# The FP6 division of the normalised rows on ScalarE, as 32 small activations a group

### What is the reference?

```python
# x: (8, 2048, 512) f32, H = 16 heads of d = 32
def attn(x):
    q, k, v = (silu(causal_conv1d(x @ W, c_w, c_b)) for each of q, k, v)   # 4 taps
    q = l2norm(q) / sqrt(d);  k = l2norm(k);  gate = x @ Wg;  beta = sigmoid(x @ Wb)
    # per token: err = (v - k S) * beta;  S += k err^T;  o = q S
    o = rmsnorm(o) * nw * silu(gate)
    return o @ Wo

def mx_quantize(t):                    # blocks of 32 along a row
    scales = max(max(abs(block)) / 7.5, 1e-30)
    q = nearest_on_fp6_grid(block / scales)
    return q, scales

def ffn(x):
    xd, wd = (q * scales for q, scales in (mx_quantize(x), mx_quantize(weight)))
    return xd @ wd.T + bias

x = x + layernorm(attn(layernorm(x)))
x = x + layernorm(ffn(layernorm(x)))
```

### Which lines change?

The two divisions of a group, one for each half of 128 rows, leave GpSimd's list. ScalarE does them in slots 7 and 8 of the same body: 16 activations a half, one for each block of 32 columns, each with its block's inverse scale as a column operand. The next step is signalled after the sixteenth. What is computed stays the same, and so does the division on VectorE after the eighth body.

```diff
@@ ScalarE, new @@
+            def divide_rows(g, n):
+
+                s = quant_made[n]
+                act.wait_ge(s.sem, s.after(g, 3))
+                for b in range(D // C):
+                    part = z_q[:, n, C * b:C * b + C]
+                    last = act.activation(part, part, ACT.Copy, scale=inv_scale[:, n, b:b + 1])
+                last.then_inc(s.sem, 1)
@@ ScalarE, in the body, after front_part and tail_part of the slot @@
+                        if (end or weight_half) and 3 * c + n in (7, 8):
+                            divide_rows(g3, 3 * c + n - 7)
                         if (end or weight_half) and 3 * c + n == 14:
                             move_d(g3, 0)
                             move_d(g3, 1)
@@ GpSimd, in the body @@
                 if finish:
                     for n in halves:
                         make_rstd("lnf", g4, n)
-                if end or weight_half:
-                    for n in halves:
-                        divide_by_scale(pool, g3, n)
                 if tail:
                     for n in halves:
                         scale_o(pool, g2, n)
```

### Where does the old version spend its time?

How to read it: one execution, slowest core, us unless ns; L and a number is a source line. 1 busy time by engine, 2 the same in 40 slices (tenths; PEclk the granted TensorE clock), 3 DMA queues, 4 the chain that set the end, 5 groups by cost and what they waited for, 6 DMA issues and landing times.

```text
span 728.5 us, 32897 instructions; the slowest of 8 cores (721.3 to 728.5 us)
## 1 busy us (share of the span) xinstructions
PE 574.2 (79%) x14459; PEld 395.8 (54%) x14459; DVE 585.5 (80%) x1294; ACT 300.7 (41%) x741; POOL 359.4 (49%) x467
## 2 busy tenths in 40 slices
PE   1368546978898799898988898989898997589445
PEld 0254335656665686477656755766567654465122
DVE  1666996799789979998999899979997899823673
ACT  2255303442544273347433644355435543324132
POOL 3004523261456366547674667557755774612342
PEclk9987666878889699999999999999999999569787
DMA  6700000011001000000020002000100010001001
GB/s 184 209 1 2 30 0 2 4 52 43 3 4 62 3 4 5 31 4 4 4 90 3 3 4 90 3 4 5 60 3 3 4 62 3 3 4 61 29 29 58
DMA packets 10461, 21.29 MB, mean 29 GB/s; under 512 B 976, under 2 KB 976, under 8 KB 10320
## 3 DMA queue, kind: packets, MB, share of 16 engines
q1 hardware_dynamic: 10320, 19.20, 8.3%
HBM read 15.01 MB, written 4.19 MB: 26 GB/s over the span
## 4 chain that ended last, share of the span: by engine, by line
DVE 55%; PE 25%; issue 9%; ACT 6%; POOL 3%; DMA 1%; SPq 0%; DVEq 0%; POOLq 0%; ACTq 0%
DVE inv L1090 13%; DVE outer L1086 11%; DVE acc L999 9%; PE bank L496 5%; PE bank L497 4%; PE bank L498 4%; PE bank L531 2%; PE bank L607 2%; DVE inv L1070 2%; PE chain_ps L543 2%; DVE inv_t L1096 2%; PE bank L589 2%; DVE grid_q L928 1%; DVE k_tok L1056 1%; DVE w_part L951 1%
## 5 line engine op out<-in xcount | busy, mean ns | idle before, releaser
L999 DVE SCALAR_TENSOR_TENSOR acc<-raw,params,acc 128x256 f32<-128x256 f32 x288 | 141.6, 546 | 19.4 <-ACT acc L708 19.3
L1090 DVE TENSOR_TENSOR inv<-inv,outer 128x30 f32<-128x30 f32 (+14 forms) x240 | 103.4, 431 | 7.5
L1086 DVE TENSOR_TENSOR outer<-inv 128x30 f32<-128x30 f32 (+14 forms) x240 | 88.5, 369 | 6.8
L607 PE MATMUL bank<-w_f,late_rows 128*128 128x512 f32 x128 | 68.4, 669 | 9.7 <-ACT gate L733 9.3
L589 PE MATMUL bank<-w_o,o_gated 128*128 128x512 f32 x128 | 64.9, 634 | 10.4 <-issue 10.4
L743 ACT ACTIVATE u_sb<-chain_ps 128x128 f32<-128x128 f32 x64 | 17.8, 279 | 118.1 <-PE chain_ps L543 118.0
L531 PE MATMUL bank<-kq 32*32 32x64 f32 x2048 | 57.7, 229 | 6.5 <-issue 6.4
L1364 POOL TENSOR_TENSOR o_rstd<-o_var,minus_half 128x16 f32<-128x16 f32 x16 | 48.3, 3031 | 28.8 <-DVE o_var L1112 28.8
L739 ACT ACTIVATE rhs<-chain_ps 128x128 f32<-128x128 f32 x64 | 17.7, 277 | 91.9 <-PE chain_ps L543 91.7
L531 PEld LDWEIGHTS bank<-kq 32*32 32x32 f32 x2048 | 36.7, 109 | 31.5 <-issue 30.8
L543 PE MATMUL chain_ps<-rhs,inv_t 32*32 32x32 f32 x2048 | 31.5, 201 | 25.0 <-DVE inv_t L1101 22.4
(11 more groups left out here) (178 smaller groups left out, 1602.5 us busy)
## 6 DMA issues: line engine op xcount, KB each, us to landing
x_in<-in_x_dram SPq DMA_DIRECT2D x8, 512.0 KB, 4.1
late_rows<-in_x_dram SPq DMA_DIRECT2D x7, 512.0 KB, 4.1
out_dram<-late_rows SPq DMA_DIRECT2D x12, 256.0 KB, 2.2
late_rows<-in_L_attn_Wk_dram SPq DMA_DIRECT2D x4, 256.0 KB, 6.8
late_rows<-in_L_attn_Wq_dram SPq DMA_DIRECT2D x4, 256.0 KB, 8.3
late_rows<-in_L_attn_Wv_dram SPq DMA_DIRECT2D x4, 256.0 KB, 8.9
late_rows<-in_L_attn_Wg_dram SPq DMA_DIRECT2D x4, 256.0 KB, 8.7
z_q<-in_L_ffn_weight_dram SPq DMA_DIRECT2D x2, 512.0 KB, 6.7
```

Of the source, the lines that this page charges most:

```text
L607: last = pe.matmul(b[:], x_dt[:, kc, P * n:P * n + P], w_f[:, kc], start=(kc == 0), stop=(kc == Q4 - 1))
L999: dve.scalar_tensor_tensor(a[:, m], r[:, m, j:j + G], conv_w[:, t, 2 * half + m, j:j + 1], a[:, m], ALU.mult, ALU.add).then_inc(conv_made. ...
L1086: dve.tensor_tensor(o, inv[:, j + 1:, j:j + 1].broadcast_to([P, n, j]), inv[:, j:j + 1, 0:j].broadcast_to([P, n, j]), ALU.mult).then_inc(s ...
L1090: dve.tensor_tensor(inv[:, j + 1:, 0:j], inv[:, j + 1:, 0:j], o, ALU.add).then_inc(s.sem, 1)
```

### How fast was the old version?

| | |
|---|---|
| time, median of 3 | 727.42 us (726.96 to 727.84) |
| profiled execution, its own time | 730.29 us |
| span of its slowest core | 728.5 us (cores 721.3 to 728.5) |
| PE busy | 574.2 us (79%) |
| DVE busy | 585.5 us (80%) |
| ACT busy | 300.7 us (41%) |
| POOL busy | 359.4 us (49%) |
| chain that ended last | DVE 55%, PE 25%, issue 9%, ACT 6%, POOL 3% |

### What happened to the run time?

Run time went down by 0.72%.

| | before | after |
|---|---|---|
| time, median of 4 | 727.19 us | 721.88 us (721.5 to 722.78) |
| ratio | | 0.9928 (0.9911 to 0.9945) |
| span of the slowest core | 728.5 us | 720.1 us |
| DVE busy | 585.5 us | 567.8 us |
| ACT busy | 300.7 us | 346.3 us |

A forecast was written before the change was run, and what follows sets the result against it. VectorE was taken to set the pace, with 55% of the chain of waits. Per group -1.3 + 2.2 = +0.9 us, over seven bodies +6 us, less idle time about +5 us: 732 us, range 722 to 741.

The forecast's parts named there:

- relief: VectorE's convolution steps beside GpSimd's division: removing that division gives VectorE back about 1.3 us a group.
- price: ScalarE's new divisions: VectorE stands for about 2.2 us a group at the rounding of the second half.
- The price of a small activation: ScalarE, 32 columns with a column operand: 0.03 + 0.2 = 0.23 us each, sixteen 3.7 us, a group 7.4 us.
- The other value that the prediction weighed: ScalarE: a small activation advances it by only 0.1 us, as six-column copies do, so nothing waits.
- VectorE's wait: VectorE at the second half's rounding: reached at 432.9, divided by 435.1, so it stands for about 2.2 us.
- The step that failed: VectorE's sum for a group: the 2.2 us wait added whole to -1.3, next convolution and last gram behind it.
- +0.9 us a group on VectorE: VectorE's sum for a group, -1.3 + 2.2; over seven bodies +6 us, about +5 us after idle time absorbs some.
- its rival: Small activations advance ScalarE by 0.1 us, nothing waits, 1.3 us come back seven times: 718 us; chance of faster 0.22.

### Why was the prediction wrong, with its relief right and its price four times too high?

**Main cause of the outcome.** GpSimd's row multiplications slow VectorE's convolution steps that run beside them, and VectorE sets the pace. With the division taken from GpSimd and given to nobody the kernel took 0.9876 of the time before, 9.0 us less. In the timeline of one late body, which all readings of a single body below come from, four convolution steps went from 3.94 to 1.57 us. Instruction by instruction they took 0.38, 1.27, 1.27 and 1.26 us beside GpSimd, with ends 1.19 us apart, and GpSimd's multiplications beside them 1.24, 1.23 and 1.22 us: each step that began beside one lasted about as long as it. ScalarE's 32 activations a group give back only part of it: with them in place and GpSimd still multiplying rows to no use, the kernel took 1.0051 of the time, 3.7 us more. -9.0 + 3.7 = -5.3 us, and the change measured -5.3 us. That it fits to a tenth is luck: each of the three has an interval of about 1.3 us to either side, and by the mean span of the eight cores they are -10.8, +4.0 and -5.0 us.

**It is contention and not order.** With GpSimd kept busy for 2.55 us by two small powers where its divisions had stood, the time was 722.3 us; with multiplications of 2.43 us at the same place it was 729.9 us. The scaling of o, next in GpSimd's list, came about equally late in both. The Trainium skill, page "SBUF — State Buffer", section "Who interferes with whom", says that a VectorE instruction with two inputs in SBUF contends with a GpSimd instruction that reads SBUF. The trace agrees for the multiplications: a convolution step reads two SBUF tiles and went from about 0.39 to 0.98 us in the mean of the four, while the masking of a gram, which reads a PSUM bank and one SBUF tile, kept its 0.41 us beside GpSimd's gate (before the change, GpSimd first):

```profile
430.14 2.50 POOL L365 TENSOR_TENSOR o_gated<-late_rows,gate 128x512 f32<-128x512 f32 x2 [2.62 <-DVE late_rows L1119]
```

```profile
430.89 0.41 DVE L1050 TENSOR_TENSOR p_t<-bank,mask_incl 128x256 f32<-128x256 f32 x1
```

It does not show it for the powers, which read SBUF too but only five elements a partition of each operand: the steps beside them stayed at 0.39 us. There the measurement decides: reading SBUF alone did not disturb them.

**The relief: right in its size, in part by luck.** The prediction took 1.3 us a group off VectorE, 9.1 us for seven bodies. Measured with nobody dividing: 9.0 us, and 1.27 us in that body. It was worked out as the share of the division's 2.43 us that the slowed steps lose. But 0.98 us was the mean of one free step and three that each lasted as long as a GpSimd multiplication, and its 0.47 us for a step alone is 0.39 us for one in a row, with which the same share would be 1.46 us. In the trace the way to the sum is longer: the four steps gained 2.37 us, and the scaling of o, moved up, took 1.1 us back (scales and one step, 1.09 and 0.71 us for 0.24 and 0.48).

**The price of a small activation: right.** Predicted 0.23 us each by the step from one to the next; sixteen advance ScalarE by 3.40 us (421.04 to 424.44), 0.212 us each. The Trainium skill, page "ScalarE: Activation LUTs", section "What ACT_TABLE_LOAD costs", has 186 ns + 0.833 ns a column, about 93 ns more for a column operand, and an overlap of 93 ns. An estimate from that page for 32 columns is 306 ns long and 213 ns of step; the trace has a median of 314 ns and 212 ns of step. The other value that the prediction weighed, 0.1 us as for copies of six columns, is ruled out (the row that it was read from shows 0.05 us).

**VectorE's wait: somewhat too long.** Predicted 2.2 us a group, measured 1.50 us in that body and 9.4 us in all, 1.34 us a body. The divisions and the copies between them took 7.1 us in place of 7.8. The prediction also started ScalarE at the time of before. Relieved of contention the convolution ended sooner and ScalarE started 2.4 us behind the start of the reciprocals and not 4.9. But VectorE reached the rounding sooner by nearly as much, so that error cancelled.

**The step that failed: the wait was added to the sum at its full length.** The prediction said that VectorE stands for 2.2 us with the next convolution behind it, and charged 7 x 2.2 = 15.4 us. The activations cost 3.7 us. Of the 11.7 us charged too much 6.0 lie in the length of the wait (15.4 us against 9.4); the other half is that even the true wait does not cost what it lasts. With 9.4 us at full length the sum would still have come out at about nought (-9.1 + 9.4) and not at -5.3. VectorE's standing time is not lost when GpSimd uses it: GpSimd ran its masks meanwhile, and the six convolution steps and the second rounding that followed met less of them. The six took 2.45 us behind the wait and 3.40 us in the kernel where nobody divides. The rounding of both halves took 1.68 us against 1.91 us. That is 1.18 us of a wait of 1.50 us given back in that body. Over the whole kernel, in the mean of the eight cores, VectorE waits 10.0 us for the divisions and is busy 5.6 us less than with nobody dividing (567.4 against 573.0 us), which leaves 4.4 us. The trial from the other side shows the same: with the rounding one slot later the wait was gone, VectorE's busy time rose by 10.1 us, and the kernel was not faster but slower than the changed one, 724.6 us.

So the prediction's +0.9 us a group on VectorE was in truth -0.86 us in that body, and -5.3 us in all against +5. It named the faster outcome as its rival, with the relief in full and no wait, at 718 us; the kernel with no division at all took 717.3 us, and the changed kernel lies between that and the time before.

**Still open.** The 4.4 us that VectorE's totals leave and the 3.7 us that the activations cost by the times agree in size. How much of it is the wait alone, and how much the recurrence that slips on ScalarE by its seven microseconds of divisions a body, was not separated. The cost is not even either: in a late body the activations cost 0.41 us (16.91 against 16.50 us from the second search for maxima to the turning of the keys) with GpSimd free and 0.43 us with it multiplying, which makes 3 us for seven bodies; the rest falls in the first bodies and was not looked into. With the rounding one slot later 2.6 us of added work were found in the query's scale, which met GpSimd there; no run tested that alone.

### What carries over to other kernels?

When two engines slow each other, an instruction's price is also what it takes from its neighbour: compare one repeated instruction's duration with and without the other engine beside it before moving work. Don't add a new wait to the sum at its length when a contending engine can use it; ask what that engine has queued, and whether the work behind the wait would have run beside it. And when work leaves an engine, look where its next contending instruction lands, since part of the contention moves with it.

### What did the runs show of the hardware that was not expected?

GpSimd's length says little of how much it disturbs. Powers on 128x5 elements that held it for 1287 ns each left convolution steps at 0.39 us; multiplications of 128x512 that held it for 1232 ns put them at 0.98 us in the mean of four, three of them at 1.26.

Tiny VectorE instructions suffer like large ones: two of 128x16 elements took 1.09 us in place of 0.24 us beside the scaling of o, and all of that fell on the first, 1014 ns in place of 167, while the second took 160. They read one SBUF tile each, as the rounding does, which took 0.95 to 1.04 us a half beside GpSimd's gate and masks and 0.57 us in the mean when it came later. A transposing reduction of 128x1024 from one SBUF tile took 1.23 us with GpSimd at work and without.

GpSimd loses too: its scaling of o took 1224 ns where it began beside convolution steps (mean of 12, before), and 1042 ns where it began beside the transposing reduction and the small steps behind it (with the powers in front).
